# Smaller token blocks in the second attention, earlier maxima, tables and final sum in an eight-core transformer kernel

## The chip, the cores and the metric

The program runs on all 8 NeuronCores of one Trainium2 chip. Each core computes one sequence of the batch on its own, without talking to the others. The time is the device time of the slowest core, in microseconds, as the median of several executions. The profiled execution is one of them, and the trace is that of its slowest core, core 4.

## What is computed

Each core holds one sequence of 512 tokens x 128 features, in float32. It passes two adaptive layers: in each, an attention and a feedforward part, both gated and normalised by a modulation vector that comes from a condition.

```python
h = layernorm(x)*(1+ca)+sa;  x = x + ga*L0_attn(h)     # 16 heads of 8, rope, softmax over all 512 tokens
h = layernorm(x)*(1+cb)+sb;  x = x + gb*L0_ffn(h)      # mixing, then 8 experts, top 2
h = layernorm(x)*(1+ca)+sa;  x = x + ga*L1_attn(h)     # below
h = layernorm(x)*(1+cb)+sb;  x = x + gb*L1_ffn(h)      # 6 layers: local attention (window 32) and gated ffn

# L1_attn: 4 heads of 128; every token attends over its own 4 heads, not over other tokens
scores = (einsum('bshd,bsgd->bshg', qr, kr) + einsum('bshd,bsgd->bshg', qi, ki)) * scale
attn = softmax(scores);  out = einsum('bshg,bsgd->bshd', attn, v)

# last step of each of the six local layers, and of the whole
x = ffn_layer(shift_tokens(x), ...) + x
```

## The kernel before

The features lie on the partitions and the tokens on the columns (a residual stream `S.xr` of 128x512), so most matmuls are 128x128 float32. Each engine has its own program, written out by hand in one block per stage, and engines wait for each other with counting semaphores. At the end of a block all engines meet.

**First attention** (`attention0`). TensorE projects queries and keys, which VectorE rotates (`rope`, `add_parts`). To compute exact scores from bf16 the values are split into three bf16 parts (`first_rest`, `last_part`), written to DRAM by six DMAs (`spill`) and laid back as a stacked tile `a0_stacked` (`lay`: two DMAs of SP for the queries, 576 KB each, and six of ScalarE's queue for the keys, 192 KB each, half of the heads at a time). The softmax needs each query's maximum first. There are NS = 64 maxima (16 heads x 4 token tiles) in four groups of GS = 16. `largest(n)` makes the scores of one (head, tile) on TensorE and `maximum(n)` reduces them on VectorE. For group 0 `largest` uses 32-row float32 tiles of `qk` and of the masked queries `first_queries` (L455); for all others it uses the stacked tile (L458) and so waits for the lays. After a group, `split_maxima` and `turn_maxima` (L408) turn its maxima to rows, ScalarE copies them (L560), and three small DMAs of SP (L379) put them into the stacked tile. `scores(n)` (L479) needs those rows of its group; it follows `largest` by LAG = 24 steps in one loop over steps. Maxima and scores share a ring of five PSUM banks. In steps 17 to 26 the loop also holds ten `modulation` matmuls (L207), which VectorE takes at step 30. POOL clears tiles, then issues eight small loads: the identity, and the seven of `load_mask` (pick table, identity in bf16, the masks and small vectors of later stages).

**Second attention** (`Attention1.run`). The tokens are cut into NB = 16 blocks of TB = 32. A block's scores are one 128x128 product of its (head, token) queries and keys, in two parts, on top of a mask matmul that leaves only the same token's entries. Four blocks are a group: `scores`, VectorE's `center` (maximum L1312, subtraction L1317), ScalarE's `exp`, VectorE's `totals`, POOL's `normalize` (L1150; VectorE's for the last group), TensorE's `turn` (L1208), ScalarE's `take_turned` (L1282), `weigh`, VectorE's `take_output`, `out`. Before it the stage projects: ScalarE writes the queries (L1268) and VectorE the keys (L1304).

**Local layers** (`LocalLayers.run`). The six layers are 12 pairs of tiles in a software pipeline. Each engine walks through a list of steps per slot (`TENSOR_SLOT`, `VECTOR_SLOT`, `POOL_SLOT` and so on), so the order of the work on an engine is fixed by its list. The steps of a pair's feedforward are `ff_center`, `ff_norm`, `ff_up`, `ff_gate`, `ff_down` and `ff_add`. PSUM has four narrow banks (`mid`), given out by the lists: `ff_up` of the third chunk and `ff_down` both use bank 3. POOL makes each layer's rotary tables (`tables(l)`, L1732 and L1736, three instructions); `tables(0)` stands before the entry norm and `tables(1)` in the second slot (`next_tables`). After the last slot VectorE scales the result by the gate and adds it to the stream in four instructions (L2032), and SP stores the two halves.

## Time and profile before

| what | us |
|---|---|
| median of 3 executions (range) | 686.55 (685.97 to 697.37) |
| the profiled execution | 686.94 |
| its span on the slowest core, core 4 | 685.0 |
| spans of the eight cores | 679.7 to 685.0 |
| first attention | about 0 to 90 |
| mixing and experts | about 90 to 180 |
| second attention | 180 to 219.9 |
| local layers, with their end | 219.9 to 685.0 |

A row of the timeline reads: start, duration, engine, line of the kernel, operation, output tile <- input tiles, shape, count of merged instructions, and in brackets the idle time before it with what ended it. PE is TensorE's matmul, PEld its weight load, DVE VectorE, ACT ScalarE, SPq and ACTq the queues that issue DMAs. A float32 matmul appears as two instructions.

### The profile page before, as it was taken

The page shows a single profiled execution, that of the slowest core. Times are in us where ns is not written, and L with a number is a line of the kernel's source. Part 1 is how long each engine was busy: PE and PEld are TensorE (multiplying, and loading weights), DVE is VectorE, ACT ScalarE, POOL GpSimd, SP SyncE. Part 2 cuts the span into 40 slices and gives each one's busy share as a digit, 9 for nine tenths or more (in the row PEclk, how much of TensorE's full clock was granted, in tenths as well). Part 3 has the DMA queues.
Part 4 walks back from the last instruction along what each step waited for, and adds up shares of the span by engine and source line. Part 5 has one row for each costly group of instructions (what it writes and reads, how often), then busy time and mean ns, then how long its engine had stood idle before and what let it go on. Part 6 is the DMA issues. An engine that isn't in the chain of part 4 may idle for free.

```text
span 685.0 us, 14634 instructions; the slowest of 8 cores (679.7 to 685.0 us)
## 1 busy us (share of the span) xinstructions
PE 618.2 (90%) x5628; PEld 415.6 (61%) x5628; DVE 474.9 (69%) x833; ACT 465.1 (68%) x825; POOL 352.7 (51%) x229
## 2 busy tenths in 40 slices
PE   6579876999789779999998999999999999999984
PEld 4342223444358357777776767676768677777772
DVE  3858714410367979797979779787979797979743
ACT  3126664535332478888888797969798888888862
POOL 7100000012002798587867678577868685858630
PEclk9659999999799899999999999999999999999998
DMA  5720053850000010040105110331024100401010
GB/s 140 146 55 1 2 163 120 224 159 0 0 1 1 2 41 8 5 140 3 47 1 133 74 48 2 85 121 48 2 54 152 24 26 5 106 2 47 1 48 16
DMA packets 31083, 38.58 MB, mean 56 GB/s; under 512 B 12529, under 2 KB 23415, under 8 KB 29959
## 3 DMA queue, kind: packets, MB, share of 16 engines
q1 hardware_dynamic: 29663, 35.78, 18.8%
q10 hardware_dynamic: 648, 1.44, 1.0%
q0 software_dynamic: 704, 0.43, 0.5%
q8 instruction: 45, 0.74, 0.5%
q14 instruction: 23, 0.19, 0.1%
HBM read 27.42 MB, written 1.05 MB: 42 GB/s over the span
## 4 chain that ended last, share of the span: by engine, by line
PE 46%; ACT 9%; issue 8%; POOL 4%; DVE 1%; ACTq 0%; DVEq 0%; POOLq 0%
PE la_wide_banks L1563 11%; PE la_banks L1623 7%; PE la_banks L1594 7%; PE la_banks L1636 7%; PE la_banks L1602 6%; PE la_banks L1580 5%; ACT la_qb L1820 2%; ACT L1891 2%; ACT la_ff_gate L1899 1%; ACT la_pn L1846 1%; PE la_banks L1653 1%; PE la_banks L1647 1%; POOL la_qkn L1758 1%; ACT la_kt L1831 1%; POOL la_t L1748 1%
## 5 line engine op out<-in xcount | busy, mean ns | idle before, releaser
L1766 POOL TENSOR_TENSOR la_pr<-la_pr,la_max 128x512 f32<-128x512 f32 x48 | 60.9, 1268 | 75.0 <-DVE la_max L1965 75.0
L1563 PE MATMUL la_wide_banks<-la_wqkv,xa 128*128 128x512 f32 x192 | 93.3, 611 | 2.8 <-issue 2.0
L1758 POOL TENSOR_TENSOR la_qkn<-la_t,la_rn 128x1024 f32<-128x1024 f32 x48 | 91.8, 1912 | 5.8 <-issue 3.7
L1748 POOL TENSOR_TENSOR la_t<-la_t 128x1024 f32<-128x1024 f32 x36 | 85.1, 2364 | 14.9 <-DVE la_t L1943 14.9
L1772 POOL TENSOR_TENSOR la_pn<-la_pn,la_rsum 128x768 f32<-128x768 f32 x48 | 70.5, 1469 | 17.5 <-DVE la_rsum L1972 16.0
L1865 ACT ACTIVATE la_pt<-la_banks 96x512 f32<-96x512 f32 (+1 forms) x96 | 53.0, 592 | 16.7 <-PE la_banks L1602 16.7
L1846 ACT ACTIVATE la_pn<-la_pr 64x512 f32<-64x512 f32 x96 | 60.2, 628 | 4.6 <-POOL la_pr L1766 3.5
L1938 DVE TENSOR_TENSOR la_t<-la_wide_banks,la_cs 128x1024 f32<-128x1024 f32 x48 | 58.1, 1210 | 7.4 <-ACT la_sq L1798 6.7
L1943 DVE TENSOR_TENSOR la_t<-la_wide_banks,la_cs 128x512 f32<-128x512 f32 x96 | 61.3, 680 | 0.0
L1970 DVE TENSOR_REDUCE la_sum<-la_pn 128x8 f32<-128x768 f32 x48 | 45.6, 950 | 21.5 <-ACT la_pn L1846 20.7
L1920 DVE TENSOR_REDUCE la_ss_floored<-la_sq 128x16 f32<-128x1024 f32 x48 | 58.2, 1213 | 0.7
L1594 PE MATMUL la_banks<-la_kt,la_qb 128*64 128x64 f32 x1536 | 52.5, 224 | 6.8 <-ACT la_kt L1831 6.2
L1594 PEld LDWEIGHTS la_banks<-la_kt,la_qb 128*64 128x64 f32 x1536 | 48.2, 138 | 16.6 <-ACT la_kt L1831 12.6
L1820 ACT ACTIVATE la_qb<-la_banks 64x512 f32<-64x512 f32 x96 | 56.5, 589 | 2.0 <-PE la_banks L1580 1.1
L1602 PE MATMUL la_banks<-square,la_pn 128*96 128x128 f32 (+1 forms) x384 | 54.8, 275 | 3.2 <-POOL la_pn L1772 2.3
L1602 PEld LDWEIGHTS la_banks<-square,la_pn 128*96 128x96 f32 (+1 forms) x384 | 42.6, 134 | 23.3 <-issue 17.7
L1580 PE MATMUL la_banks<-square,la_qkn 128*128 128x128 f32 x384 | 51.6, 278 | 2.7 <-POOL la_qkn L1758 2.7
L1798 ACT ACTIVATE la_sq<-la_wide_banks 128x1024 f32<-128x1024 f32 x48 | 49.2, 1024 | 5.8 <-PE la_wide_banks L1563 5.0
L1580 PEld LDWEIGHTS la_banks<-square,la_qkn 128*128 128x128 f32 x384 | 43.3, 141 | 14.2 <-issue 8.4
L1563 PEld LDWEIGHTS la_wide_banks<-la_wqkv,xa 128*128 128x128 f32 x192 | 33.7, 195 | 28.8 <-issue 27.0
L909 POOL MEMSET rt_parts<- 128x384 f32 x1 | 0.4, 418 | 98.1 <-POOLq L734 98.1
L642 DVE TENSOR_REDUCE a_max<-a_ring 128x1 f32<-128x512 f32 x64 | 40.3, 683 | 14.9 <-PE a_ring L458 14.9
(259 smaller groups left out, 1233.4 us busy)
## 6 DMA issues: line engine op xcount, KB each, us to landing
la_wqkv<-in_L_ffn_Wqkv SPq DMA_DIRECT2D x6, 1536.0 KB, 8.2
la_vp<-la_vn SPq DMA_DIRECT2D x24, 256.0 KB, 3.4
la_wo<-in_L_ffn_Wo SPq DMA_DIRECT2D x6, 512.0 KB
la_vp<-la_vn SPq DMA_DIRECT2D x24, 128.0 KB, 2.3
moe_w<-in_L_ffn_w SPq DMA_DIRECT2D x1, 2048.0 KB, 11.8
la_w<-in_L_ffn_W SPq DMA_DIRECT2D x6, 341.0 KB
a_stacked<-a_scratch_q SPq DMA_DIRECT2D x2, 576.0 KB
a_stacked<-a_scratch_k ACTq DMA_DIRECT2D x6, 192.0 KB
```

What stands on the lines that cost most here:

```text
L1563: mm = pe.matmul(to[:, half, :], x, me.wqkv[:, w, at:at + BANK], start=True, stop=True)
L1580: tr = pe.transpose(to[:, P * j:P * j + P], qkn[:, m, at:at + P], S.ident[:, :])
L1594: mm = pe.matmul(to[r:r + HALF, HALF * p:HALF * p + HALF], qb[:, n % 2, p, w, :], kt[:, p, at:at + 2 * WIN], start=True, stop=True, skip_g ...
L1602: tr = pe.transpose(to[0:keys, P * j:P * j + P], pn[:, (2 * n + u) % 4, NPAIR // 2 * v + j, 0:keys], S.ident[:, :])
L1748: pool.tensor_tensor(t1[:, m, :], t1[:, m, :], t2[:, m, :], ALU.add).then_inc(sem["rotated"], 1)
L1758: pool.tensor_tensor(qkn[:, m, :].rearrange("p (h d) -> p h d", h=H2), t1[:, m, :].rearrange("p (h d) -> p h d", h=H2), rn[:, m, :].unsque ...
L1766: pool.tensor_tensor(pr[:, u, :, :], pr[:, u, :, :], mx[:, i, :].unsqueeze(2).broadcast_to([P, NPAIR, 2 * WIN]), ALU.subtract).then_inc(se ...
L1772: pool.tensor_tensor(pn[:, i, :, keys], pn[:, i, :, keys], rs[:, i, :].unsqueeze(2).broadcast_to([P, NPAIR, 3 * WIN]), ALU.mult).then_inc( ...
L1820: ins = act.activation(qb[r, n % 2, 4 * g:4 * g + 4, :, WIN * half:WIN * half + WIN], mid[r, j, :].rearrange("p (a w t) -> p a w t", a=4, ...
L1846: ins = act.activation(pn[r, i, :, at:at + 2 * WIN], pr[r, u, :, :], ACT.Exp, scale=QK_SCALE)
L1920: dve.tensor_reduce(floored[:, m, :, 0], sq[:, m, :].rearrange("p (h d) -> p h d", h=H2), AX_X, ALU.add).then_inc(sem["raw_sums"], 1)
L1943: ins = dve.tensor_tensor(to2[:, :, to], raw[:, :, other], cs[:, w, 1, i, m, to].unsqueeze(1).broadcast_to([P, H2, hd]), ALU.mult)
```

## The change

- First attention: the maxima of the first eight steps of group 1 become row-tile matmuls too (`EARLY = LAG` = 24 steps instead of GS = 16), from a second masked copy of the queries, which one more ScalarE pass writes. Steps from 24 on wait for all lays at once. The order of heads and tiles within a group is the same for maxima and scores. The ten modulations stand before the loop, and VectorE takes them before its first maximum. POOL waits for the lays before it issues the seven loads of `load_mask`.
- Second attention: each block of 32 tokens is scored as two blocks of TS = 16 (SUBS = 2) in the two halves of the output partitions, so that a row has 64 keys instead of 128. The queries are laid token by token with the heads innermost, the keys in runs of 16. The product with the reciprocal sums becomes two instructions over 64 partitions each, into a tile that POOL clears first.
- Local layers: `tables(1)` stands behind `tables(0)`, ahead of the entry norm's result. The last pair's `ff_down` uses bank 1. For the last two pairs VectorE adds bias, residual and gate to the stream behind `ff_norm` (`add_stream`), so that `ff_add` is one instruction that ends at the stream, and each half is stored from there.

```diff
-    max_bank = [n % (RING if n < GS else MAXB) for n in range(NS)]
+    EARLY = LAG
+    max_bank = [n % (RING if n < EARLY else MAXB) for n in range(NS)]
@@ attention0, gpsimd
                 pool.dma_start(S.ident, C["ident"]).then_inc(ident_loaded, 16)
+                for part in range(len(HEADS)):
+                    for x in range(2):
+                        pool.wait_ge(stacked[x][part], 16 * LAYS[x])
                 load_mask(pool)
@@ attention0, tensor
                 def largest(n):
-                    g, c, j = max_of(n)
+                    g, c, j = head_of(n)
...
-                    if n == GS:
+                    if n in (0, GS) and n < EARLY:
+                        pe.wait_ge(sm["cast_step"], MASKED[g])
+                    if n == EARLY:
                         pe.wait_ge(sm["ones_ready"], 16)
-                    if n in (GS, GS + 2 * TT):
-
-                        for x in range(2):
-                            pe.wait_ge(stacked[x][h // (H0 // 2)], 16 * LAYS[x])
+                        for part in range(len(HEADS)):
+                            for x in range(2):
+                                pe.wait_ge(stacked[x][part], 16 * LAYS[x])
...
-                    if n < GS:
+                    if n < EARLY:
                         rows = slice(ROW * j, ROW * j + ROW)
-                        mm = pe.matmul(ring[:, max_bank[n], :], first_queries[rows, P * c:P * c + P], qk[rows, 1, :],
+                        mm = pe.matmul(ring[:, max_bank[n], :], masked[g][rows, P * c:P * c + P], qk[rows, 1, :],
@@ scores
                     if n == 0:
-                        pe.wait_ge(sm["max_ready"], GS)
-                        for part in range(2):
-                            for x in range(2):
-                                pe.wait_ge(stacked[x][part], 16 * LAYS[x])
+                        pe.wait_ge(sm["max_ready"], EARLY)
@@
                 values()
+                for l in range(2):
+                    pe.wait_ge(wmod_loaded[l], 16)
+                    for j in range(2 if l == 0 else 0, 6):
+                        mm = modulation(core, pe, og[:, 1, 6 * l + j:6 * l + j + 1], l, j)
+                mm.then_inc(sm["mod_done"], 1)
...
-                    if GS < step <= GS + 10:
-
-                        l, j = divmod(step - GS + 1, 6)
-                        modulation(core, pe, og[:, 1, 6 * l + j:6 * l + j + 1], l, j).then_inc(sm["mod_done"], 1)
@@ attention0, scalar
+                act.activation(masked[1], qk[:, 0, :], ACT.Identity, scale=S.row_heads[:, 1:2]).then_inc(sm["cast_step"], 1)
@@ attention0, vector
                 add_bias()
+                dve.wait_ge(sm["mod_done"], 1)
+                dve.tensor_copy(S.mod_raw[:, :, :].rearrange("p l j -> p (l j)")[:, 2:12], og[:, 1, 2:12]).then_inc(sm["mod_taken"], 1)
@@ Attention1.run
-                    eng.tensor_tensor(pn[:, g % 2, :, :], pr[:, g % 2, :, :], rs[:, g % 2, :].unsqueeze(2).broadcast_to([P, GB, P]),
-                                      ALU.mult).then_inc(sem["weights_ready" if g < NG - 1 else "last_weights_ready"], 1)
+                    for i in range(SUBS):
+                        r = slice(KEYS1 * i, KEYS1 * i + KEYS1)
+                        to = pn[r, g % 2, :, :].rearrange("p n (h t) -> p n h t", h=H1)[:, :, :, TS * i:TS * i + TS]
+                        ins = eng.tensor_tensor(to, pr[r, g % 2, :, :].rearrange("p n (h t) -> p n h t", h=H1),
+                                                rs[r, g % 2, :].unsqueeze(2).unsqueeze(3).broadcast_to([KEYS1, GB, H1, TS]), ALU.mult)
...
+                    pool.memset(pn[:, :, :, :].rearrange("p i n m -> p (i n m)"), 0.0).then_inc(sem["weights_zeroed"], 1)
...
-                        for i in range(GB):
+                        for n in range(GB):
                             for part in range(PARTS):
-                                mm = pe.matmul(ps[:, g % 2, P * i:P * i + P],
-                                               qp[:, part, GB * g + i, :, :].rearrange("p h t -> p (h t)"),
-                                               kp[:, part, GB * g + i, :, :].rearrange("p h t -> p (h t)"),
+                                for i in range(SUBS):
+                                    block = SUBS * (GB * g + n) + i
+                                    mm = pe.matmul(ps[KEYS1 * i:KEYS1 * i + KEYS1, g % 2, KEYS1 * n:KEYS1 * n + KEYS1],
+                                                   qp[:, part, TS * block:TS * block + TS, :].rearrange("p t h -> p (t h)"),
+                                                   kp[:, part, block, :, :].rearrange("p h t -> p (h t)"),
...
-                            act.activation(qp[:, part, :, h, :], ring[:, h % 2, :].rearrange("p (n t) -> p n t", t=TB),
+                            act.activation(qp[:, part, :, h], ring[:, h % 2, :],
@@ LocalLayers
+                    if (name, k - stage) == ("ff_down", PAIRS - 1):
+                        bank = 1
...
-                        if b % 2 and b // 2 + 1 < DEPTH:
+                        if b % 2 and 2 <= b // 2 + 1 < DEPTH:
                             tables(b // 2 + 1)
...
                     tables(0)
+                    tables(1)
                     for i in range(HALVES):
                         norm.applied(pool, i)
...
+                    def add_stream(b):
+
+                        i, at = b - (PAIRS - HALVES), PAIR * (b % 2)
+                        to, done = half_of(S.xr)(i), 2 * (b - (PAIRS - HALVES))
+                        for (r, gated), (_, x) in zip(in_place(xs(DEPTH), at, PAIR), in_place(S.xb, at, PAIR)):
+                            ins = dve.tensor_scalar(gated, x, me.b2[r, b // 2 % 2:b // 2 % 2 + 1], S.mod[r, 1, 5, 0:1], ALU.add, ALU.mult)
+                        ins.then_inc(sem["stream_added"], 1)
+                        dve.wait_ge(sem["stream_added"], done + 1)
+                        for r, gated in in_place(xs(DEPTH), at, PAIR):
+                            ins = dve.tensor_tensor(to[r, :], to[r, :], gated, ALU.add)
+                        ins.then_inc(sem["stream_added"], 1)
...
+                        if b >= PAIRS - HALVES:
+                            to = half_of(S.xr)(b - (PAIRS - HALVES))
+                            dve.wait_ge(sem["stream_added"], 2 * (b - (PAIRS - HALVES) + 1))
+                            dve.scalar_tensor_tensor(out=to, in0=mid[:, j, 0:PAIR], scalar=S.mod[:, 1, 5, 0:1], in1=to,
+                                                     op0=ALU.mult, op1=ALU.add).then_inc(moved[j], 1)
+                            return
...
-                    for i in range(HALVES):
-                        j, count = place[("ff_down", PAIRS - HALVES + i)]
-                        dve.wait_ge(moved[j], count)
-                        to = half_of(S.xr)(i)
-                        for r, x in in_place(xs(DEPTH), HT * i, HT):
-                            ins = dve.scalar_tensor_tensor(out=to[r, :], in0=x, scalar=S.mod[r, 1, 5, 0:1], in1=to[r, :],
-                                                           op0=ALU.mult, op1=ALU.add)
-                        ins.then_inc(sem["stream_done"], 1)
```

## Rows read from the trace of the kernel before

**Rows 1.** The page: span, and busy time of each engine with its share.
```profile
span 685.0 us, 14634 instructions; the slowest of 8 cores (679.7 to 685.0 us)
...
PE 618.2 (90%) x5628; PEld 415.6 (61%) x5628; DVE 474.9 (69%) x833; ACT 465.1 (68%) x825; POOL 352.7 (51%) x229
```
**Rows 2.** Windows: length, busy time of PE, PEld, DVE, ACT, POOL, clock, DMA share, GB/s.
```profile
22.00:26.00 4.00, 3.95 (x12) 3.34 (x14) 4.00 (x7) 0.00 (x0) 0.00 (x0) 0.50 0.53 112
...
197.20:219.90 22.70, 20.82 (x244) 19.40 (x244) 15.66 (x29) 4.58 (x8) 3.12 (x4) 1.00 0.00 1
```
**Rows 3.** The timeline of the first attention, from the first modulations to the first score.
```profile
8.38 0.93 PEld L207 LDWEIGHTS a_og<-cond_silu,wmod 128*128 128x128 f32 x4 [0.39 <-issue]
...
21.32 9.65 DVE L642 TENSOR_REDUCE a_max<-a_ring 128x1 f32<-128x512 f32 x16
...
38.97 1.01 PE L458 MATMUL a_ring<-a_stacked 128*128 128x512 bf16 x2 [8.87 <-DMA a_stacked<-a_scratch_k]
...
42.39 1.93 SPq L379 DMA_DIRECT2D a_stacked<-a_parts  x3
...
45.58 0.59 PE L479 MATMUL a_ring<-a_stacked 128*128 128x512 bf16 x1
```
**Rows 4.** Windows of half a microsecond while the last lays land.
```profile
39.50:40.00 0.50, 0.50 (x4) 0.41 (x3) 0.41 (x1) 0.00 (x0) 0.00 (x0) 0.50 0.06 16
...
41.00:41.50 0.50, 0.50 (x4) 0.32 (x3) 0.48 (x1) 0.00 (x0) 0.00 (x0) 0.50 0.15 33
41.50:42.00 0.50, 0.50 (x4) 0.38 (x2) 0.00 (x0) 0.22 (x1) 0.00 (x0) 0.50 0.00 0
```
**Rows 5.** The timeline of the second attention: projections, first group, last turn.
```profile
187.69 1.45 ACT L1268 ACTIVATE a_q<-a_ring,a_tbias,a_trig 128x512 f32<-128x512 f32 x2 [3.20 <-PE a_ring L1166]
...
199.41 0.69 DVE L1312 TENSOR_REDUCE a_max<-a_s 128x4 f32<-128x512 f32 x1 [2.34 <-PE a_s L1193]
199.43 1.95 PE L1193 MATMUL a_s<-a_k,a_q 128*128 128x128 f32 x16
...
202.50 1.04 POOL L1150 TENSOR_TENSOR a_pn<-a_p,a_rsum 128x512 f32<-128x512 f32 x1 [25.60 <-DVE a_rsum L1329]
...
214.86 0.60 PE L1208 MATMUL a_ring<-square,a_pn 128*128 128x128 f32 x4
```
**Rows 6.** The timeline of the local layers' entry: POOL's wait, second tables, first product.
```profile
225.53 3.52 POOL L1785 MEMSET la_qb<- 128x4096 f32 x1 [2.79 <-DVE xa L190]
...
249.53 1.26 POOL L1732 TENSOR_TENSOR la_cs<-la_rope,la_qks 128x512 f32<-128x512 f32 x1
...
250.60 2.09 PE L1594 MATMUL la_banks<-la_kt,la_qb 128*64 128x64 f32 x64 [0.83 <-ACT la_kt L1831]
...
252.13 1.47 POOL L1772 TENSOR_TENSOR la_pn<-la_pn,la_rsum 128x768 f32<-128x768 f32 x1
...
253.74 0.61 PE L1602 MATMUL la_banks<-square,la_pn 128*96 128x128 f32 x4 [1.05 <-POOL la_pn L1772]
```
**Rows 7.** The timeline of the last slots and the end.
```profile
642.64 0.68 DVE L1990 TENSOR_SCALAR la_ff_h<-la_ff_work,la_ln 128x256 f32<-128x256 f32 x1
...
650.76 2.08 PE L1594 MATMUL la_banks<-la_kt,la_qb 128*64 128x64 f32 x64 [0.35 <-ACT la_kt L1831]
...
672.20 0.41 DVE L1990 TENSOR_SCALAR la_ff_h<-la_ff_work,la_ln 128x256 f32<-128x256 f32 x1
...
675.30 0.48 DVE L1997 SCALAR_TENSOR_TENSOR la_ff_hidden<-la_banks,la_b,la_ff_gate 128x256 f32<-128x256 f32 x1 [2.69 <-ACT la_ff_gate L1899]
...
678.23 1.56 PE L1670 MATMUL la_banks<-la_ff_hidden,la_w 128*128 128x256 f32 x6 [1.08 <-DVE la_ff_hidden L1997]
679.84 0.98 DVE L2006 SCALAR_TENSOR_TENSOR xa<-la_banks,la_b,xb 64x256 f32<-64x256 f32 x2 [1.66 <-PE la_banks L1670]
680.85 1.98 DVE L2032 SCALAR_TENSOR_TENSOR xr<-xa,mod,xr 64x256 f32<-64x256 f32 x4
```

More of the change, by code:

```diff
@@ L63, in constants @@
     c["lower"] = np.broadcast_to(np.tril(np.ones((E0, E0), f), -1).reshape(1, -1), (P, E0 * E0)).copy()
[L65 to L66 removed]
+    query, key = np.arange(P) // H1 % TS, np.arange(H1 * TS) % TS
+    c["mask1"] = np.where(query[:, None] == key[None, :], 0, NEG).astype(f)
     q = (np.arange(P) % WIN)[:, None]
@@ L291, in attention0 @@
         cond = core.sb(ctx, "cond", [P, 2])
-        first_queries = ta[:, 0, :]
+        masked = [ta[:, g, :] for g in range(2)]
         on = tb[:, 0, :].rearrange("p (c m) -> p c m", c=TT)
```

63 lines of the change are left out of this document (31 added, 32 removed).

## The prediction, made before the changed kernel ran

> **What bounds the kernel now.** I read the page first, then the windows by stage, then the timeline around each edit, and took each edit's price where its own stage waits. TensorE is busy for 90% of the slowest core's span [rows 1], so work off TensorE is worth time only where TensorE waits for it. The edits lie in four places: the maxima of the first attention, the second attention, the entry of the local layers, and the end. The 400 us of local layers between the last two are not touched.
>
> In the first attention the row-tile maxima of group 0 keep VectorE busy from 21.32 for 9.65 us, 0.603 each. Then TensorE waits 8.87 us for the DMA that lays the stacked queries and keys [rows 3]. From 38.97 it makes eight stacked maxima with a modulation matmul behind most of them, and the first score starts only at 45.58. In the second attention TensorE, VectorE and POOL follow each other in a chain: TensorE is busy for 20.8 of 22.7 us at the full clock [rows 2], but VectorE waits 2.34 us for the first scores and POOL's product comes last before the turns [rows 5]. At the entry of the local layers POOL idles 2.79 us for the norm, and pays for the second tables at 249.53, while its product is what TensorE waits for [rows 6]. The end is a chain with nothing beside it [rows 7].
>
> **Part 1, the front.** Eight maxima of group 1 become row-tile matmuls, which need no stacked tile, so they fill the wait. Their VectorE work is 8 x 0.603 = 4.8 us. What comes before them grows: the ten modulations now precede the first maximum. Two of them cost 0.93 us at 8.38 [rows 3], so ten cost about 4.65 us. TensorE ends the value projection at 16.8 by the timeline, so the first maximum starts at about 21.5 and its result is there at 22.6 to 23.5 (one to two us for a 512-wide f32 matmul, by clock). VectorE is thus 1.3 to 2.1 us late. It ends group 0 at 32.3 to 33.2, splits the maxima (1.2 us by the timeline, 31.0 to 32.2), and ends all 24 at 38.4 to 39.3. The rows of group 0 take their own path: split to 34.4, four transposes about 1 us, ScalarE 0.6, then SP's DMAs, issued before at 42.39 and landed by 45.58, so at most 3.2 us: 39.3 at the latest.
>
> What is late next is the second half of the stacked tile. Step 24 waits for all of it. The windows show the large flow ending at 39.5, with one engine's worth (0.06 of the share, 16 GB/s) running on and nothing after 41.5 [rows 4]. I read this as the tail of the last lay and take 41.4. The first score then starts at about 41.5 instead of 45.58: 4.1 us. The modulations leave steps 24 to 26: two such steps take 1.09 us each (45.58 [rows 3] to 46.67) where later ones at the same clock take 0.86 (49.43 to 50.28); three save 0.7, together 4.8. I take **4.5 us** of the 4.8. Bounds: 2.5 if the rows or VectorE come 2 us later than worked out, 6 if the stacked tile lands at 39.5, or earlier because POOL's seven small loads (0.43 MB on the software queue) now stand behind it. POOL has no work until the experts, and the pick table and masks are needed far behind 50 us, so moving those loads costs nothing; were they late, the experts would wait. SP's queue is unchanged there. The additional ScalarE pass (0.72 us as the first one) stands before a wait of ScalarE for the spills that ends at 24.0.
>
> **Part 2, the second attention.** Token blocks go from 32 to 16, so each row has 64 keys, not 128. Per group of four, TensorE's scores were 16 instructions in 1.95 us [rows 5]. Now there are 32 of the shape 128*64 128x64, alternating between two column halves, as the local layers' score does: 64 in 2.09 [rows 6], so 1.04. The mask matmul halves too (0.1). This is 1.0 per group. VectorE's maximum, subtraction and sum go from 512 to 256 columns: 0.69 [rows 5] to about 0.42, for which a 128x256 pass with nothing beside it stands at 0.41 [rows 7]. ScalarE's exponential goes from 0.63 to 0.42, by the norms' passes of that size. POOL's product becomes two of 64 partitions x 256. By 1.04 for 512 [rows 5] and 1.47 for 768 [rows 6] the slope is 0.43 per 256, so 0.61 each, 1.22 in all: 0.2 dearer. VectorE's own last product is two of 0.42, 0.15 dearer. I followed the order of both queues: first scores 1.0 earlier, then 0.27 + 0.27 + 0.27 off the chain (the exponential is behind the value bias), 0.2 back: the first turn comes 1.4 us earlier (203.6 to 202.2). Scores 2 and 3 then take 1.0 less each, and VectorE and POOL keep ahead of turns 1 and 2. The last turn, 214.86 [rows 5], comes at 211.2. Behind it nothing changes: **3.6 us**. The zeroing of the weight tile by POOL, about 0.9 us, lies in its idle 25.6 us [rows 5]. Bounds 2.5 and 4.
>
> ScalarE's query writes now step 16 bytes instead of running on. No row has such a write; it reads at such a step without loss (the turned weights, 0.58 for 512 columns against 0.60 for straight copies). I take the 1.45 us per head of [rows 5] unchanged, and twice it as the upper bound. The Trainium skill ("SBUF — State Buffer", section "Door 1: The DMA port swizzle") says that SBUF has lines of 16 bytes and that each access that crosses to a new line pays; by it every f32 written here pays. The keys keep runs of 16 floats.
>
> **Part 3, tables.** POOL's three tables instructions, 2.65 us, move from 249.53 into the idle 2.79 us before 225.53 [rows 6]: they end within 0.1 us of the norm. The product behind them then starts when its sums are there (about 250.0) and ends at 251.5. But TensorE's scores end only at 252.69, so the turn moves from 253.74 to 252.75: **1.0 us**, not 2.65. Against it stands POOL working beside the norm's VectorE passes. A like pass took 0.68 us beside POOL and 0.41 without [rows 7]; two such halves stand before the first projection, 0.3 to 0.5. Net **0.6 us**, bounds -0.3 and 1.0.
>
> **Part 4, the end.** The last down projection used the bank of its own third up projection, so its six instructions, 1.56 us, waited for VectorE's last gate [rows 7]. In another bank two thirds run earlier: 0.95 saved. Then 0.98 (add) and 1.98 (four scaled adds) become one pass of 0.49: 682.83 less 679.84 is 3.0, less 0.49 is 2.5. The four new passes of the last pair, about 1.6 us, lie in VectorE's idle 2.69 us before its first gate at 675.3. Those of the pair before stand in a full slot. There they hold up the mask, the sum and the gates behind them in VectorE's queue: 2.3 us with POOL beside them, against idle 1.10 and 0.60, so the gates end 0.7 later; the following score had waited 0.35 us for ScalarE, so it costs 0.35. Net **3.05 us**, bounds 2 and 3.4.
>
> **The sum.** 4.5 + 3.6 + 0.6 + 3.05 = 11.75 us. The profiled execution took 686.94 (span 685.0), 0.4 above the median 686.55 of three. 686.94 - 11.75 = 675.2 for that execution, and 674.8 set against the median. A time under 672.8 is faster by over 2%, about what a measurement of this kernel can tell from no change.
>
> **Rivals.**
> *ScalarE bound by its strided writes.* For: the step is new. Against: strided reads are free. If each costs double, four heads take 4 x 2.9 = 11.6 us from 187.7, plus gaps, so queries are ready at about 200.2 instead of before 197.2: 3 us back, 677.8. Chance 0.10. The Trainium skill (the page and section named above) would have this one.
> *The clock falls in part of the second attention.* The row-tile maxima ran TensorE busy for 3.95 of 4 us and the granted clock stayed at 0.50 [rows 2]: busy small tiles did not bring it up. If 4 us of work run at 1.2 GHz, 679. Chance 0.08.
> *The same for all of it, slower than before.* TensorE's work there is by my list about 17 us at full rate; at half it adds 17, which outweighs the 11.75: 692. It decides from 11.75 us of work on. Against: 20.8 of 22.7 us busy held 1.00, and my gaps are under 2 us. Chance 0.02.
> *The front doesn't shift.* If the rows' DMAs, queued on SP behind 1.15 MB of lays, land at 43.5, 2 us are lost: 676.8. For: the same queue; against: the lays are over by 41.5. Chance 0.12.
> *More than worked out.* The stacked tile lands before 39.5 without POOL's loads beside it, and the tables cost the norm nothing: 2 us more, 672.5. Chance 0.13.
> *As summed*, 674.8: 0.55.
>
> **Numbers.** The range 671.0 to 680.5 takes in the early landing below and the strided writes or a part of the clock loss above; under 671 I leave 0.08, over 680.5 0.07. Faster by over 2% is most of the fifth case and the low side of the summed one: 0.23. Slower by over 2% (over 700.3) needs the clock case and more: 0.02. The rest, 0.75, is within 2%.
>
> **What would show it.** First score at about 41.5 with TensorE's wait before it ended by the DMA of the stacked tile; if by the rows' DMA, the fourth rival. Scores of the second attention at about 1.04 us for 32 instructions and the full clock; query writes of 0.77 each, or near 1.5. The last turn about 25.7 us behind the second attention's first projection (185.54 to 214.86 is 29.3 before). POOL's second tables 2.7 us behind its first, and the norm's passes 0.42 or 0.68 beside them. After the last gate one pair of down instructions, one VectorE pass of 0.49 and the store. It would be wrong if a stage that I leave alone (experts, 360 us of local layers) changed its length by over 1 us.

## The result, and the profile after

| | before | after |
|---|---|---|
| median, us | 688.0 (4 executions, 685.97 to 697.37) | 679.75 (4 executions, 676.61 to 681.0) |
| profiled execution: time, span of the slowest core | 686.94, 685.0 | 679.99, 677.9 |
| mean span of the eight cores in it | 681.8 | 671.6 |

The ratio is 0.9893, 95% interval 0.9863 to 0.9923: a gain of about 8.3 us (688.0 less 679.75), clear of the interval but within 2%. 674.8 was predicted, from a sum of 11.75 us against a median of 686.55.

In many executions of either kernel some cores ran at a mean granted clock of about 0.92 and took 15 to 20 us longer, so that only cores whose clock was over 0.95 are compared.

The profile after by core (span, mean granted clock) shows why one core is a poor ruler for the other seven:

```profile
core 0: 668.3 us, clock 0.972
core 2: 677.9 us, clock 0.960
core 3: 674.4 us, clock 0.962
core 4: 669.9 us, clock 0.969
```

Core 4, from which all rows of the prediction were read, was the slowest before and is 15.1 us shorter now; core 2 went from 683.3 to 677.9 only. So I take every stage on every core, from the start of the first or last record of one of its lines. Times in us, means of the cores; the third column pools 18 cores, the eight of this profile and those over 0.95 of three later ones (a_again, a_third and pool_early, below):

| stretch | before, 8 cores | after, 18 cores | gain | predicted |
|---|---|---|---|---|
| to the first score | 44.5 | 41.2 | 3.3 | 4.1 |
| from there to the second attention's first projection (experts and norms) | 140.5 | 140.3 | 0.2 | 0.4 |
| second attention, first projection to its last add but one | 31.2 | 28.7 | 2.5 | 3.6 |
| from there to the first ff_down (entry of the local layers) | 67.9 | 67.1 | 0.8 | 0.6 |
| first to last ff_down | 392.1 | 392.1 | 0 | 0.6 of the end's 3.05 |
| last ff_down to the end | 5.6 | 3.1 | 2.5 | 2.45 of the 3.05 |
| span | 681.8 | 672.6 | 9.1 | 11.75 |

(The prediction's 4.5 for the front was 4.1 to the first score and 0.4 for modulations that leave the steps behind it. In the last two rows its 0.95 for the bank less the 0.35 for the full slot is put to the run of slots, and 2.45 to the end.) The standard error of a row is at most 0.6 before and 0.3 after, and 0.7 for either span. That the slowest core gained 8.3 and the mean one 9.1 in these executions is within what cores differ by.

The front after, timeline of core 4, answers to [rows 3]:

```profile
14.79 2.29 PE L209 MATMUL a_og<-cond_silu,wmod 128*128 128x1 f32 x20
19.68 9.65 DVE L640 TENSOR_REDUCE a_max<-a_ring 128x1 f32<-128x512 f32 x16
21.30 1.68 SPq L325 DMA_DIRECT2D a_stacked<-a_scratch_q  x2
32.32 1.93 SPq L380 DMA_DIRECT2D a_stacked<-a_parts  x3
33.70 3.08 DVE L640 TENSOR_REDUCE a_max<-a_ring 128x1 f32<-128x512 f32 x5 [1.31 <-PE a_ring L456]
38.62 0.63 PE L477 MATMUL a_ring<-a_stacked 128*128 128x512 bf16 x1 [3.25 <-DMA a_stacked<-a_parts]
```

VectorE is through with its 24 maxima at 36.8, and TensorE still waits 3.25 us, for transfers. On this core the maxima fill 5.6 of the 8.87 us of before; behind them stands a DMA, on every core. The ten modulations took 2.29 us, not the 4.65 of the prediction, and VectorE wasn't late by them: its first maximum starts at 21.1 in the mean of the eight cores, 21.4 before, since VectorE's own earlier work, not TensorE's, is what stands ahead of it.

The second attention, same core, answers to [rows 5]:

```profile
182.00 8.58 ACT L1276 ACTIVATE a_q<-a_ring,a_tbias,a_trig 128x512 f32<-128x512 f32 x8 [3.19 <-PE a_ring L1172]
190.68 0.27 PE L1195 MATMUL a_s<-a_mask,identb 128*128 128x256 bf16 x1 [1.05 <-ACT a_q L1276]
190.88 1.15 PE L1201 MATMUL a_s<-a_k,a_q 128*64 128x64 f32 x32
192.07 0.42 DVE L1320 TENSOR_REDUCE a_max<-a_s 128x4 f32<-128x256 f32 x1 [2.02 <-PE a_s L1201]
194.24 1.27 POOL L1153 TENSOR_TENSOR a_pn<-a_p,a_rsum 64x256 f32<-64x256 f32 x2 [18.14 <-DVE a_rsum L1337]
205.22 0.60 PE L1216 MATMUL a_ring<-square,a_pn 128*128 128x128 f32 x4
209.64 0.35 DVE L1375 SCALAR_TENSOR_TENSOR xr<-a_s,mod,xr 128x128 f32<-128x128 f32 x1
```

Before, core 4 had the same two ends of the chain at:

```profile
197.22 0.38 PE L1189 MATMUL a_s<-a_mask,identb 128*128 128x512 bf16 x1 [0.70 <-DVE a_k L1304]
219.28 0.35 DVE L1367 SCALAR_TENSOR_TENSOR xr<-a_s,mod,xr 128x128 f32<-128x128 f32 x1
```

Eight query writes take 8.58 us back to back, 1.07 each where two took 1.45 before (0.73 each), and the first score waits for ScalarE. The clock stayed up, as the window over the groups shows (length, busy time of PE, PEld, DVE, ACT, POOL, clock, DMA share, GB/s):

```profile
190.70:205.90 15.20, 13.96 (x279) 12.36 (x280) 10.58 (x25) 3.51 (x8) 3.65 (x6) 1.00 0.01 3
```

The maxima and POOL's product came out as costed (0.42 and 1.27 for 0.42 and 1.22), the scores a little dearer (1.15 for 1.04).

The entry, and the slot of the last pair but one, answer to [rows 6, 7]:

```profile
213.05 1.27 POOL L1743 TENSOR_TENSOR la_cs<-la_rope,la_qks 128x512 f32<-128x512 f32 x1
213.59 1.61 DVE L192 TENSOR_SCALAR xa<-norm_work,mod 64x256 f32<-64x256 f32 x2
214.28 1.51 POOL L1747 TENSOR_TENSOR la_cs<-la_rope,la_qks 128x256 f32<-128x256 f32 x2
215.69 0.84 DVE L192 TENSOR_SCALAR xa<-norm_work,mod 64x256 f32<-64x256 f32 x2
...
629.94 1.94 POOL L1769 TENSOR_TENSOR la_qkn<-la_t,la_rn 128x1024 f32<-128x1024 f32 x1
630.05 2.42 DVE L1999 TENSOR_SCALAR xa<-xb,la_b,mod 64x256 f32<-64x256 f32 x2
632.50 0.85 DVE L2003 TENSOR_TENSOR xr<-xr,xa 64x256 f32<-64x256 f32 x2
633.38 0.69 DVE L1973 TENSOR_TENSOR la_pr<-la_banks,la_mask 128x512 f32<-128x512 f32 x1
634.13 0.66 PE L1670 MATMUL la_banks<-la_ff_h,la_w 128*85 128x256 f32 x2 [1.91 <-DVE la_pr L1973]
635.81 1.21 DVE L2023 SCALAR_TENSOR_TENSOR la_ff_hidden<-la_banks,la_b,la_ff_gate 128x256 f32<-128x256 f32 x3
...
660.82 0.83 DVE L1999 TENSOR_SCALAR xa<-xb,la_b,mod 64x256 f32<-64x256 f32 x2
...
666.40 0.70 PE L1680 MATMUL la_banks<-la_ff_hidden,la_w 85*128 85x256 f32 x2 [0.15 <-DVE la_ff_hidden L2023]
667.14 0.48 DVE L2034 SCALAR_TENSOR_TENSOR xr<-la_banks,mod,xr 128x256 f32<-128x256 f32 x1 [0.79 <-PE la_banks L1680]
```

Beside POOL's tables the norm's pair takes 1.61 us, without them 0.84. In the full slot (that of the last pair but one, where every engine still has another pair's work), the mask stands behind 3.3 us of adds, and TensorE's third up projection waits 1.91 us for it. The end itself is the short chain that was worked out.

### The profile page after: what moved, and what is told of

The parts are those of the page before. It is cut to its first block, busy times and chain, and to the rows that moved or that the text cites. A ratio compares the mean times of both kernels' runs of the same rounds, so it can differ in the third digit from the quotient of the medians.

```text
span 677.9 us, 14784 instructions; the slowest of 8 cores (668.3 to 677.9 us)
## 1 busy us (share of the span) xinstructions
PE 620.2 (91%) x5695; PEld 413.9 (61%) x5700; DVE 474.2 (70%) x836; ACT 468.5 (69%) x826; POOL 354.8 (52%) x233
## 4 chain that ended last, share of the span: by engine, by line
PE 47%; ACT 8%; issue 7%; POOL 4%; DVE 2%; ACTq 0%; POOLq 0%; DVEq 0%
PE la_wide_banks L1573 11%; PE la_banks L1633 7%; PE la_banks L1604 7%; PE la_banks L1646 7%; PE la_banks L1612 6%; PE la_banks L1590 5%; ACT la_qb L1832 2%; ACT L1903 2%; ACT la_ff_gate L1911 1%; POOL la_qkn L1769 1%; ACT la_pn L1858 1%; ACT la_kt L1843 1%; POOL la_t L1759 1%; PE la_banks L1663 1%; PE la_banks L1657 1%
## 5 line engine op out<-in xcount | busy, mean ns | idle before, releaser
L1573 PE MATMUL la_wide_banks<-la_wqkv,xa 128*128 128x512 f32 x192 | 91.2, 598 | 5.1 <-issue 2.7
L1590 PEld LDWEIGHTS la_banks<-square,la_qkn 128*128 128x128 f32 x384 | 43.6, 142 | 15.2 <-issue 8.6
L1646 PE MATMUL la_banks<-la_os,la_wo 128*128 128x128 f32 x384 | 47.7, 277 | 0.8 <-ACT la_os L1885 0.8
L1646 PEld LDWEIGHTS la_banks<-la_os,la_wo 128*128 128x128 f32 x384 | 44.7, 192 | 3.4 <-ACT la_os L1885 3.4
```

Of the source, the lines that this page charges most:

```text
L1573: mm = pe.matmul(to[:, half, :], x, me.wqkv[:, w, at:at + BANK], start=True, stop=True)
L1590: tr = pe.transpose(to[:, P * j:P * j + P], qkn[:, m, at:at + P], S.ident[:, :])
L1646: mm = pe.matmul(to[:, 0:P], me.wo[:, layer_of(n) % 2, p, :], os_[:, n % 2, p, :], start=(p == 0), stop=(p == NPAIR - 1))
```

## The experiments

A measured time here is the mean span of the cores over 0.95, over all executions of a kernel, with its standard error, beside the same for the kernel before on the same chip. A ratio is that of the slowest cores' times to the kernel before, with its 95% interval. The letters of the theories are those of the expectation that stands above each result. Of the edits the lines that matter are shown; "..." marks what is left out.

**The same kernel again, and each part undone.**

> The changed kernel itself, timed again beside the kernel before. The numbers of its first timing: the slowest core of the profiled run came down by 7.1 us against the core that was slowest before (span 685.0 to 677.9), but the median of the eight cores by about 10.9 us (681.9 to 671.0). Theory A, the sum of 11.75 us was about right for a core, and what is missing lies in how far the slowest of the eight stands from the middle one, which no edit sets: over more runs the core medians differ by 9 to 11 us, while the distance from the slowest core to the median one wanders between 1 and 7 us in either kernel. Theory B, the sum is too large for every core by 3 to 4 us (a part of it is given back): the core medians too differ by only 7 to 8 us over more runs, and the distance of the slowest core is the same in both kernels.

Measured: 674.0 ± 0.6 against 680.6 ± 0.3 before (44 and 70 cores), so 6.6 us; ratio 0.9906 (0.9865 to 0.9947). Theory A, that the sum was right for a core, falls; it was too large for every core.

The front undone:

```
-    EARLY = LAG
...
-    max_bank = [n % (RING if n < EARLY else MAXB) for n in range(NS)]
+    max_bank = [n % (RING if n < GS else MAXB) for n in range(NS)]
...
```

> The changed kernel with its first attention as before (eight row-tile maxima, the modulations between the maxima of the second group, the waits for the stacked heads where they were). Theory A: the first score goes back to where it was, about 4.5 us later on each core, the spans of the stretches behind it are those of the changed kernel, so the kernel is 4 to 5 us slower than the changed one and 3.5 to 4.5 us faster than the one before (ratio 0.993 to 0.995). Theory B, what the front gives is given back behind it (the clock or a transfer then comes at another time): within 1.5 us of the changed kernel.

Measured: 675.7 ± 0.6, 1.7 above the changed kernel; its first score is at 43.6 (mean of its six cores), against 41.2. The front is worth 1.7 by the spans and 2.4 by the first score, and nothing of it is given back behind (141.0 us to the next mark, 140.3 in the changed kernel). The result lies between the two theories: the 4.5 was too much.

The second attention undone:

```
-TS = TB // SUBS
...
-qp = S.sb(ctx, "a1_q", [P, PARTS, T, H1])
-kp = S.sb(ctx, "a1_k", [P, PARTS, NB * SUBS, H1, TS])
...
+qp, kp = (S.sb(ctx, "a1_" + n, [P, PARTS, NB, H1, TB]) for n in "qk")
```

> The changed kernel with the second attention as before (blocks of 32 tokens, full 128x128 scores). Theory A: the stretch from its first score to the entry of the local layers is back at 21.6 us from 18.55, but the first score comes some 0.5 to 1 us earlier, since ScalarE's query writes are contiguous again (0.77 instead of 1.07 us each): 2 to 3 us slower than the changed kernel. Theory B, the strided writes took back what the smaller scores gave: within 1 us of the changed kernel.

Measured: 676.6 ± 0.5, 2.6 above; the attention takes 31.7 us against 28.7; ratio 0.9943 (0.9907 to 0.9979). As expected in size.

The end undone:

```
-                        if b >= PAIRS - HALVES:
-                            add_stream(b)
...
+                    for i in range(HALVES):
...
+                            ins = dve.scalar_tensor_tensor(out=to[r, :], in0=x, scalar=S.mod[r, 1, 5, 0:1], in1=to[r, :],
```

> The changed kernel with the end as before (the gated add of the stream behind the last ff_add, the last ff_down on bank 3). Theory A: the last stretch, from the last ff_down's start to the end, is back at 5.6 us from 3.0, and in the slot before the last pair the mask no longer waits behind VectorE's two long adds of 2.42 and 0.85 us, which takes 1 to 2 us off there: 1 to 2 us slower than the changed kernel in all. Theory B, VectorE's adds in the full slot cost nothing on the path: 2.6 to 3 us slower. Theory C, they cost as much as the end gives: no difference within 0.7 us.

Measured: 674.8 ± 0.4, 0.8 above. Its end is 5.6 us against 3.1; its run of slots, 391.3 ± 1.0 on four cores against 392.1 ± 0.3, is too coarse to say how much of the 2.5 us the full slot takes back. The spans put the result between A and C, and late_stream below settles it.

**The tables, the query writes and the late add.**

```
-                        if b % 2 and 2 <= b // 2 + 1 < DEPTH:
+                        if b % 2 and b // 2 + 1 < DEPTH:
...
-                    tables(1)
```

> The changed kernel with POOL's second tables made where they were, in the slot of the second layer's entry. Theory A (moving them pays): the stretch from the end of the second attention to the first projection of the local layers shortens by 0.75 us, from 6.1 to 5.35, since VectorE's two norm_work-to-xa adds no longer run beside POOL's tables, but the stretches behind it (first projection to first turned weights, from there to the first ff_down, and the run of slots) lengthen by more, about 1.3 us in all: 0.5 to 1 us slower than the changed kernel. Theory B (the move only costs): nothing behind the entry lengthens, and the kernel is 0.5 to 0.8 us faster.

Measured: 676.2 ± 0.4 (682.7 ± 0.3 before beside it; ratio 0.9908, 0.9877 to 0.9939). The stretch to the first projection is 5.35 us against 6.1, the one from there to the first ff_down 62.5 against 61.0. The move pays 1.45 and costs 0.75: 0.7 net, theory A. The 0.75 is the same on every core. The 1.45 is a mean that also holds at which clock a core's first projections ran: q_flat below, with the tables where the change put them, had 62.3. From the local layers' first score to their first turned weights it is 12.4 us against 11.1 (11.2 in q_flat), so 1.2 to 1.3 is the tables' own.

```
-act.activation(qp[:, part, :, h], ring
+act.activation(qp[:, part, :, :].rearrange("p t h -> p (t h)")[:, T * h:T * h + T], ring
```

> The changed kernel, but ScalarE writes each head's queries of the second attention as one contiguous run of 512 elements instead of one element in four (scores then read them in the wrong order, so the second attention computes with permuted queries; the work is the same in shape and count). Theory A: each of the eight writes drops from 1.07 to 0.77 us, VectorE's keys are then the last thing ahead of the first score, and the stretch from the first projection to the first score goes from 9.75 to 8.8 us at full clock: 1 us off every core. Theory B: the writes are as long as before because of something else than their stride (the 512 elements are the same): no change.

Core 5 of it, timeline:

```profile
190.31 1.45 ACT L1276 ACTIVATE a_q<-a_ring,a_tbias,a_trig 128x512 f32<-128x512 f32 x2 [0.27 <-PE a_ring L1172]
191.17 1.53 DVE L1312 TENSOR_SCALAR a_k<-a_ring,a_bqk,a_trig 128x512 f32<-128x512 f32 x2 [0.19 <-PE a_ring L1172]
192.84 0.27 PE L1195 MATMUL a_s<-a_mask,identb 128*128 128x256 bf16 x1 [0.70 <-DVE a_k L1312]
```

Two writes are back at 1.45 us, so the stride is the whole of the difference (1.07 against 0.73), and VectorE ends last ahead of the score. Where the projections run at the full clock, 8.8 us from first projection to first score instead of 9.75. But the mean of the cores is 10.0 against 10.2: where the first projections run at half clock, the writes wait for TensorE anyway (10.5 to 11.9 us on five of its eight cores, 10.8 on four in the changed kernel). The kernel: 675.6 ± 0.5, 7.1 below the kernel before, no difference to be told. So theory A is right on the write and on the cores at full clock, and wrong on the kernel.

```
-                        if b >= PAIRS - HALVES:
+                        if b == PAIRS - 1:
+                            add_first_half()
                             add_stream(b)
...
```

> The changed kernel, but for the first half of the tokens the gated add of the stream is made in the last slot, where VectorE is idle (the last but one pair's ff_add is as before, and its two gated adds of about 0.4 us come ahead of the last pair's stream add), instead of two adds of 2.42 and one of 0.85 us in the full slot before. Theory A (the adds in the full slot delay the mask and the third ff_up by about 1.9 us): that slot is 1.5 to 2 us shorter, the stretch from the last ff_down to the end stays 3.0 us, so every core is 1.5 to 2 us faster than in the changed kernel. Theory B (the delay is taken up again by a later wait): within 0.5 us.

Core 4 of it, timeline of the slot of the last pair but one, and of the last:

```profile
636.47 0.68 DVE L1976 TENSOR_TENSOR la_pr<-la_banks,la_mask 128x512 f32<-128x512 f32 x1
636.74 0.59 PE L1670 MATMUL la_banks<-la_ff_h,la_w 128*128 128x256 f32 x2
638.47 0.59 PE L1670 MATMUL la_banks<-la_ff_h,la_w 128*85 128x256 f32 x2
640.76 1.26 DVE L2037 SCALAR_TENSOR_TENSOR la_ff_hidden<-la_banks,la_b,la_ff_gate 128x256 f32<-128x256 f32 x3 [0.60 <-ACT la_ff_gate L1914]
...
666.85 0.97 DVE L2003 SCALAR_TENSOR_TENSOR xr<-xa,mod,xr 64x256 f32<-64x256 f32 x2
669.63 0.48 DVE L2037 SCALAR_TENSOR_TENSOR la_ff_hidden<-la_banks,la_b,la_ff_gate 128x256 f32<-128x256 f32 x1
```

The mask is ahead of the up projections again, the third of them waits for nothing, and the gates come 4.02 us behind the first up projection (640.76 less 636.74) where the changed kernel has 5.48 (635.81 less 630.33): the adds in the full slot make the gates 1.46 us later, on every core of every profile. What that costs shows from that slot's first up projection to the end of the program: 42.7 ± 0.3 us before (8 cores), 40.7 ± 0.1 in the ten kernels with the change's end (55 cores), 38.9 ± 0.2 in the five with the late add (36 cores). So the full slot takes 1.8 us back, theory A. The last slot takes the adds for nothing: there the gates come no later than before. The kernel: 674.9 ± 0.4 against 682.7, 7.9 us, ratio 0.9886 (0.9854 to 0.9918).

> The changed kernel with the first half's gated add in the last slot, again. First timing: 0.9886 of the kernel before, undisturbed cores 7.85 us below it, the run of slots to the last ff_down 390.6 us against 392.1. Expected again: 7.5 to 8.5 us below the kernel before on undisturbed cores and 1 to 1.5 us below the changed kernel. If the first time was chance: no more than 7 us.

Again on another chip: 672.1 ± 0.7 against 680.8 ± 0.4, 8.6 us. Over both it is some 1.3 us faster than the changed kernel (6.6 and 7.4 us on its chips) and has the largest gain here. The spans alone, each with an error of 0.4 to 0.7, would hardly show so little; the slot's own rows do.

The tables behind POOL's three clears, with the late add:

```
-                    tables(1)
...
                     pool.memset(vn[:, 3, :], 0.0).then_inc(sem["zeroed"], 1)
+                    tables(1)
```

> The changed kernel with the late gated add of the run before this one and the second tables placed behind POOL's three clears, so that they no longer run beside VectorE's entry norm. Theory A: 1.5 to 2 us from the add and 0.5 to 0.75 us from the entry, 2 to 2.7 us faster than the changed kernel on every core. Theory B (the second tables, ending about 2.8 us later, then delay POOL's first rotation): the entry gives nothing, or 1 us is lost there.

Measured: 675.4 ± 0.4, ratio 0.9906 (0.9875 to 0.9937). The norm is free again (5.34 us), but from the first projection to the first ff_down it takes 63.2 us against 61.0. Theory B: POOL's first rotation starts 8.6 us behind the first projection, where the changed kernel has 6.2, and 2.2 us are lost for 0.8 won. Where the change put the tables is the better place.

**The front: which transfer?**

> The changed kernel once more, as the yardstick of the three runs beside it. Cores whose mean granted clock is over 0.95 took 680.6 us (before) and 674.0 us (changed) beside each other in its second timing, 6.6 us apart. Theory C, formed from that timing: the sum of 11.75 us was read from one slow core and is too large for the mean core in two terms, the front (predicted 4.5; the first exponential stands 21.8 and 21.0 us behind the issue of the first laid queries with the old front, and 18.7 to 19.4 with the new one, so 2 to 3 us) and the adds in the full slot (predicted 0.35, 1.5 to 1.9). Expected: 6 to 8 us between the cores of over 0.95, and the first exponential 18.7 to 19.4 us behind that issue again. If the sum were right per core: 11 to 12 us.

Measured: 673.5 ± 0.6 against 680.9 ± 0.4, 7.4 us; first exponential 19.0 us behind the first lay's issue. As theory C has it.

```
-                for part in range(len(HEADS)):
-                    for x in range(2):
-                        pool.wait_ge(stacked[x][part], 16 * LAYS[x])
```

> The changed kernel with POOL's seven small loads (the experts' pick table, masks and vectors) issued as early as before, instead of behind the laid heads. Theory C1 (the laid heads' transfers are bound by their own size and queues): TensorE's first matmul on the laid heads stays 18.0 to 18.4 us behind the issue of the first laid queries (mean of the cores), and the time is that of the changed kernel within 1 us. Theory C2 (the small loads take bandwidth from them): it comes 0.5 to 1.5 us later, and so does the first score.

Measured: TensorE's first matmul on the laid heads 17.5 us behind the issue, 673.6 ± 0.3. With the loads issued from 14 to 19 us, ahead of the lays, the matmul comes no later (17.5, where C1 had 18.0 to 18.4): the small loads take nothing from the lays that is seen here.

```
-            cols = slice(T * heads.start, T * heads.stop)
...
+            rows = scratch[x].rearrange(order, g=NG)[:, :, 2 * T * part:2 * T * part + 2 * T]
...
```

> The changed kernel with the halves of the laid heads chosen so that the first half holds groups 0 and 1 and the second groups 2 and 3, in place of heads 0 to 7 and 8 to 15. The maxima of the second half of group 1 and the scores of groups 0 and 1 then need the first half alone, and TensorE waits for the second only at the first maximum of group 2. For it, queries are laid by three transfers a half instead of one, and each row comes in runs of 2 KB instead of 8 KB. Theory C (all that bounds the first score is the landing of the last laid half): the first half landed 12.8 to 16 us behind the issue in the kernel before (mean 14.7), so the first matmul on it comes at about 14.7 to 15.5 us instead of 18.1, the first score is 2.5 to 3.5 us earlier, and the kernel 2 to 3 us faster. Rival D (the rows of the maxima, issued about 11 us behind the first laid queries and behind the laid queries on SP's queue, land no earlier than the second half): the first maxima come earlier, the first score does not; within 0.7 us. Rival E (four times as many runs a quarter as long land later, as each run has a cost of its own): 1 us or more slower.

Core 3 of it, timeline:

```profile
34.94 1.94 SPq L379 DMA_DIRECT2D a_stacked<-a_parts  x3
39.66 0.38 PE L458 MATMUL a_ring<-a_stacked 128*128 128x512 bf16 x1 [2.15 <-DVE a_max L639]
45.29 0.61 PE L476 MATMUL a_ring<-a_stacked 128*128 128x512 bf16 x1 [5.25 <-DMA a_stacked<-a_parts]
```

The first half is there by 39.66, and then the score waits 5.25 us for the rows of the maxima: 4 KB each, issued at 34.94, there at 45.29, 10.3 us later. Before, the same rows took 3.2 us at most [rows 3], since the lays had landed. 674.5 ± 0.6, 1.0 slower than the changed kernel beside it. Rival D held: the first score is no earlier. Rival E held too: the last laid half landed 20.0 us behind the first lay's issue in the mean, where the changed kernel has 17.4 and the kernel before 18.0, and the first exponential came at 20.7, 1.7 later than without the edit.

> The changed kernel with the halves of the laid heads by groups (as the run before this one) and the first half's gated add in the last slot. Cores over 0.95 with the late add alone were 7.85 us below the kernel before beside it. Theory C: the two gains add, 2.5 us and 1.5 us, so 3.5 to 4.5 us below the changed kernel and some 10 to 11 us below the one before; a ratio near 0.984. If rival D or E of the run before holds: 1 to 1.5 us below the changed kernel at most.

Measured: 673.2 ± 0.5 against 680.9, 7.7 us, 0.3 more than the changed kernel beside it. Theory C falls with it; by rivals D and E the front adds nothing.

Is it SP's queue that holds the rows? Two kernels issue them from POOL's:

```
+                pool.wait_ge(sm["rows_taken"], 1)
+                for i in range(NP):
+                    pool.dma_start(qs[KR + i:KR + i + 1, 0, :, :]..., mb[GH * i:GH * (i + 1), 0, :])
```

> The changed kernel, but POOL issues the three transfers of group 0's maxima rows, on its own queue, instead of SP behind the laid queries. Theory G (order within SP's queue holds the rows back, about 9 us from issue to landing): the first score never waits for the rows any more, only for the laid halves at 18.0 us behind the first lay's issue; the first exponential comes at 18.5 to 18.9 instead of 19.0, a gain of 0.5 us at most. Rival H (bandwidth holds them back, whichever queue they are on): no difference, or later by what POOL's issue costs.

> The halves of the laid heads by groups, POOL's queue for group 0's maxima rows, and the late gated add. Theory G: the first half is laid at 16.5 us behind the first lay's issue and the rows, issued at 11 us behind it and 3 to 4 us on their way, are there before it, so the first exponential comes at 17 to 17.5 instead of 19.0: with the late add 3 us below the changed kernel. Rival H: the rows still land 9 us after their issue, the first exponential stays at 20.6, and only the late add counts (0 to 1 us below the changed kernel).

Core 1 of best3, timeline:

```profile
35.74 1.53 POOL L350 DMA_DIRECT2D a_stacked<-a_parts  x3 [20.68 <-ACT a_parts L560]
39.31 0.59 PE L462 MATMUL a_ring<-a_stacked 128*128 128x512 bf16 x1 [0.78 <-DMA a_stacked<-a_scratch_k]
44.69 0.61 PE L480 MATMUL a_ring<-a_stacked 128*128 128x512 bf16 x1 [4.80 <-DMA a_stacked<-a_parts]
```

From another queue the rows still land 9 us after their issue on this core, 6.4 to 9.4 on all cores of the two kernels, and the score waits 4.80 us. rows_pool: 674.3 ± 0.4, first exponential at 19.4. best3: 674.6 ± 0.6, at 20.4. (The ratio of rows_pool, 0.9652, sets two executions with every core over 0.95 against executions of the kernel before that had none such, so it doesn't tell of the edit.) So it is not the order in SP's queue: rival H, in its result. The semaphore times of the traces say it more sharply. In the changed kernel, front2, rows_pool and best3, on each of the 32 cores, the rows landed between 0.4 us before and 0.6 us after the last laid half, from whichever queue they came. Each of POOL's three copies is counted in 16 parts: the first parts were there 1.4 us after the issue, the last with the end of the lays. Whether the late parts share bandwidth with the lays (2.3 MB in all) or stand behind them in the DMA engines, these runs don't tell apart. In none of these kernels did the first score start before nearly all of the lays had landed, whatever order its parts were wanted in; fewer bytes in the lays was not tried.

> The kernel before, once more, for a second set of stage times. By the first set (means of the eight cores): first score 44.5, from there to the second attention's first projection 140.5, to the end of that attention 31.3, to the first ff_down 67.9, to the last ff_down's start 392.1, to the end 5.6. Theory C (the terms of the sum were misread on one core, nothing between the edits moved): first score at 43.5 to 45, the stretches within 1 us of these on undisturbed cores. Rival F (what the changed kernel loses is lost in the experts): the experts' stretch is then 1 us or more shorter here than the 140.4 of the changed one.

Measured: 681.3 ± 0.5 against 680.8 ± 0.4 for the same kernel beside it, and first score at 44.2 (44.5 in the first set). No core of its profile was over 0.95, so rival F is tested by the table above alone: 140.5 before and 140.3 after, nothing lost there.

## Why the prediction was wrong where it was

**The front, 4.5 predicted, 3.3 by stages, 1.7 to 2.4 by undoing it.** The mechanism was right: the 24 maxima are done ahead of the stacked tile, and TensorE's wait ends by a DMA, at 38.6 to 42.3 on the eight cores where 41.5 was forecast. The failed step is what that was set against, "The first score then starts at about 41.5 instead of 45.58: 4.1 us". On core 4 the last laid half landed at 41.41, as read, and the first score came 4.2 us behind it. Over the eight cores of the same trace that distance is 2.0 to 4.3 us, 3.2 in the mean. The step took one slow core for all. (Core 4's own first score came 7.0 us earlier, at 38.62, because this time its lays were issued 2.3 us earlier and landed faster; that is the luck of one execution.)

The fourth rival had its mechanism, the rows held up by the lays, though not its price: after the change they land 5.8 to 8.4 us after their issue (32.32 to 38.29 on core 4) and not within 3.2, but that is only 0.2 to 0.6 us behind the last laid half. 3.2 less about 0.4 makes 2.8, and that is what wider sets of cores show: first score at 44.1 ± 0.5 with the old front (14 cores, two profiles), at 41.2 ± 0.2 with the new one (63 cores, eleven profiles), 2.9 apart. Counted from the first lay's issue it is 20.9 and 18.4, 2.5 apart. Two further terms were off without a consequence: the modulations and VectorE's delay, as said above, and of the 0.4 behind the first score no more than 0.2 was seen, within the error.

**The second attention, 3.6 predicted, 2.5 to 3.0 measured.** The clock held (the second and third rivals, neither of which came), and so did maxima and product. From the mask matmul ahead of the first scores to the last add, every core gained 3.1 us (22.1 to 19.0; the mask's record is missing on two cores before, where VectorE's first maximum gives the same). To the first turn that is 1.5, with 1.4 forecast; from the first to the last turn 1.6, with 2.2 forecast, since each further group's scores gained 0.8 us (1.95 to 1.15) and not 1.0. That is the first term that was mis-sized. The failed step stands ahead of the chain: "I take the 1.45 us per head of [rows 5] unchanged". It was 2.15. This is the first rival in part: the bound was twice, the price half again as much. As VectorE's keys take 1.53 of every 1.72 us beside it, only 0.95 us of it came through where the projections ran at full clock (8.8 to 9.8 us from first projection to first score), and 0.6 in the mean of the cores (9.6 to 10.2). 3.1 less 0.6 is the 2.5. The Trainium skill ("SBUF — State Buffer", section "Door 1: The DMA port swizzle") has each access to a new 16-byte line pay; the trace agrees in sign, with 0.34 us for 512 such writes. The forecast of 25.7 us to the last turn (29.3 before) was again core 4's: it measured 25.4 there, but its projections before had run partly at half clock.

**The tables, 0.6 predicted, 0.7 to 0.8 measured**, but as the difference of two terms that were both too small: 0.75 us at the norm where 0.3 to 0.5 was set, and 1.2 to 1.45 instead of 1.0 won behind.

**The end, 3.05 predicted, 2.0 to 2.5 measured.** The chain at the end was right (2.5). The failed step is the full slot: "so the gates end 0.7 later; the following score had waited 0.35 us for ScalarE, so it costs 0.35". The gates ended 1.46 later and cost 1.8 us (40.7 less 38.9 to the end, above). The four passes took 2.42 + 0.85 = 3.3 us where 2.3 had been set beside POOL, and the third up projection, not only the next score, waited for the mask behind them. That uses up the bank's 0.95 and more.

The four terms as measured on the 18 cores make 3.3 + 2.5 + 0.8 + 2.5 = 9.1 us, and the spans of many more cores give 6.6 and 7.4. The traces lie about 1 us off the means of their kernels on either side (681.8 against 680.6 to 680.9 before, 672.6 against 673.5 and 674.0 after). On the wider sets of cores the front is 2.5 to 2.9 and the end 2.0, so that the terms make 7.7 to 8.2, and what is left is about the size of the errors. That the slowest core decides the time added noise; a bias is not shown by these runs.

## What to carry to other kernels

Read a stage on all the cores before pricing what ends it: the slowest core of one execution is slow somewhere, and a term set against its mark contains that. When a wait is filled with work, ask what else is under way beside the transfer that ends it: a 4 KB copy issued into 2.3 MB of other copies landed here when they did, from either queue. Work that is put "ahead of the end" belongs in a slot where its engine idles: the adds of the first half cost 1.8 us in the full slot and nothing in the last.

## What was not expected of the hardware

- ScalarE writing every fourth f32 (a step of 16 bytes): 1.07 us for 128x512, against 0.73 in one run (q_flat), while reading at such a step had cost nothing (0.58 against 0.60).
- Three DMAs of 4 KB, from SP's queue or POOL's, took 6 to 11 us from issue to landing beside 2.3 MB of other copies and landed with the last of them, and at most 3.2 us without.
- VectorE's two passes of 64x256 with two scalars took 2.42 us beside POOL's 128x1024 product (1.94 us of them) and 0.83 us with POOL idle; the norm's took 1.61 beside POOL's tables and 0.84 without.
